# Four-layer graph network on one core: attention walked in batches of four items, v's tiles and k's columns set between the first scores

**Profiler page.** How to read it: one execution, slowest core, us unless ns; L and a number is a source line. 1 busy time by engine, 2 the same in 40 slices (tenths; PEclk the granted TensorE clock), 3 DMA queues, 4 the chain that set the end, 5 groups by cost and what they waited for, 6 DMA issues and landing times.

```text
span 563.0 us, 7873 instructions
## 1 busy us (share of the span) xinstructions
PE 526.3 (93%) x2540; PEld 348.2 (62%) x2540; DVE 393.3 (70%) x963; ACT 226.0 (40%) x473; POOL 270.6 (48%) x258
## 2 busy tenths in 40 slices
PE   7999999999998999998899999998999998999881
PEld 2334344445875555876677888878877885554760
DVE  6996889899988778766665853656327635775647
ACT  2130170005327775466341233234625226775435
POOL 5557566667938765004441651443342653776000
PEclk9999999999999999999999999999999999999996
DMA  6960000000366220315742554222461853100001
GB/s 202 369 224 1 1 0 1 0 0 2 95 235 219 70 57 1 112 57 141 204 141 76 166 168 116 75 67 63 118 190 56 260 165 84 49 1 1 0 1 75
DMA packets 30169, 54.37 MB, mean 97 GB/s; under 512 B 4962, under 2 KB 6446, under 8 KB 29624
## 3 DMA queue, kind: packets, MB, share of 16 engines
q1 hardware_dynamic: 17212, 29.50, 16.8%
q0 software_dynamic: 11696, 18.91, 11.6%
q10 hardware_dynamic: 1228, 5.54, 2.6%
HBM read 51.78 MB, written 2.17 MB: 96 GB/s over the span
## 4 chain that ended last, share of the span: by engine, by line
PE 73%; DVE 8%; POOL 5%; ACT 5%; issue 4%; DMA 4%; SPq 1%; DVEq 0%; POOLq 0%; ACTq 0%
PE bank L533 16%; PE bank L510 11%; PE bank L512 10%; PE bank L511 10%; PE bank L628 5%; PE bank L612 4%; PE bank L603 3%; PE bank L705 3%; PE bank L707 3%; PE bank L706 3%; POOL edge_bias L412 2%; DMA keyb<-edge_keys 2%; POOL wl L369 2%; PE bank L580 1%; PE bank L496 1%
## 5 line engine op out<-in xcount | busy, mean ns | idle before, releaser
L369 POOL TENSOR_TENSOR wl<-wraw,wh 128x512 fp32r<-128x512 f32 (+1 forms) x78 | 104.8, 1361 | 91.0 <-DMA wh<-w 15.4
L533 PE MATMUL bank<-hot 128*128 128x512 bf16 x544 | 121.2, 384 | 5.4 <-DVE hot L1140 5.4
L533 PEld LDWEIGHTS bank<-hot 128*128 128x128 bf16 x544 | 53.1, 99 | 73.7 <-DVE hot L1140 10.4
L412 POOL DMA_INDIRECT edge_bias<-ewn,cell_at x68 | 77.8, 1144 | 38.6 <-DVE cell_at L1134 17.5
L510 PE MATMUL bank<-wh,tl 128*128 128x512 f32 x176 | 70.9, 403 | 0.6 <-POOL wl L369 0.5
L512 PE MATMUL bank<-wh,th 128*128 128x512 f32 x176 | 68.8, 391 | 0.0
L511 PE MATMUL bank<-wl,th 128*128 128x512 f32 x176 | 68.8, 391 | 0.0
L1140 DVE TENSOR_SCALAR hot<-iota,pair_dst,digit 128x1024 bf16<-128x1024 f16 x68 | 42.7, 628 | 0.0
L833 ACT ACTIVATE sp<-sp,peak 128x512 f32<-128x512 f32 x44 | 31.8, 722 | 24.8 <-DVE peak L1280 24.4
L1121 DVE SCALAR_TENSOR_TENSOR eq<-keyb,key,later 128x384 f16<-128x384 f16 (+1 forms) x68 | 41.0, 625 | 0.0
L510 PEld LDWEIGHTS bank<-wh,tl 128*128 128x128 f32 x176 | 33.0, 188 | 11.9 <-issue 4.2
(11 more groups left out here) (202 smaller groups left out, 1068.3 us busy)
## 6 DMA issues: line engine op xcount, KB each, us to landing
wraw<-w SPq DMA_DIRECT2D x26, 256.0 KB
wh<-w POOLq DMA_DIRECT2D x6, 1024.0 KB, 5.9
keyb<-edge_keys ACTq DMA_DIRECT2D x4, 1088.0 KB, 11.7
wh<-w_rel POOLq DMA_DIRECT2D x4, 1024.0 KB, 6.0
wraw<-w_rel SPq DMA_DIRECT2D x16, 256.0 KB
wraw<-w_qkv SPq DMA_DIRECT2D x8, 256.0 KB
wh<-w_o POOLq DMA_DIRECT2D x2, 1024.0 KB, 6.3
wraw<-w_o SPq DMA_DIRECT2D x8, 256.0 KB
```

What stands on the lines that cost most here:

```text
L369: pool.tensor_tensor(wl[n % WSLOTS][:, k, 0:width], wraw[:, q % 3, 0:width], wh[n % WSLOTS][:, k, 0:width], ALU.subtract).then_inc(s["w_lo ...
L412: pool.indirect_dma_start(out=bias_dram, out_offset=bass.IndirectOffsetOnAxis(ap=cell_at[:, c:c + 1], axis=0), in_=ewn[:, c:c + 1], in_off ...
L533: mm = pe.matmul(ps(name)[:], hot[:, slot, 0, i * P:(i + 1) * P], hot[:, slot, 1 + kind, :], start=False, stop=last, skip_group_check=True)
```

**Starting point.**

| | before |
|---|---|
| median of 3 runs | 565.23 us (563.3 to 565.58) |
| the profiled execution's own time | 565.05 us |
| its span in the trace | 563.0 us |
| PE busy | 526.3 us (93%) |
| DVE busy | 393.3 us (70%) |
| ACT busy | 226.0 us (40%) |
| POOL busy | 270.6 us (48%) |
| chain that ended last | PE 73%, DVE 8%, POOL 5%, ACT 5%, issue 4%, DMA 4% |

**Reference program.**

```python
# layer 0: dense masked attention over 512 nodes, 8 heads of 64
bias[dst, src] = edge_weight                      # -1e9 elsewhere, 0 on the diagonal
q, k, v = split(x @ Wqkv.T + bqkv)                # per head
attn = softmax(q @ k.T / sqrt(64) + bias)
h = layer_norm(x + (attn @ v) @ Wo.T + bo)
h = layer_norm(h + h @ W1.T + b1)
x = layer_norm(x + h)
...                                               # layers 1 and 2: graph convolution, relational convolution
# layer 3: attention over the edges, computed dense with log(edge count) as the bias
x1 = layer_norm(h + attention(h) @ Wo)
f  = relu(x1 @ W1 + b1) @ W2 + b2                 # hidden width 256
out = layer_norm(h + layer_norm(x1 + f))
```

**Change tried.** In both attentions the items go in batches of four: PE does four scores, then four transposes of the batch before, then up to two quarters of mix. Transposes get three banks, mix one bank for its first three pairs of heads. In layer 0 the first batch of scores is issued ahead of v's tiles, two of which follow each of the first two batches. In layer 3 only k's column 0 is computed first; the columns 1 and 2 follow the first batch and column 3 the second. POOL does the low part of weight 2 before it issues a load, and those of weights 3 and 4 (before: 4 and 5) between the scalings; the low part of weight 5 comes after them. The hidden product of the last layer goes to its own bank for each half of the rows, so that activation, low part and the next product start by halves. Two of the last four normalisations move from DVE to ACT.

```diff
-            use(("probT", a, m), 4 + m % 2)
+            use(("probT", a, m), 4 + m % 3)
         for p in range(HEADS // 2):
-            use(("mix", a, p), 6 + p % 2)
+            use(("mix", a, p), 7 if p < 3 else 3)
...
-    tiles("v0", 0)
+    tiles("v0", 4)
...
-    tiles("hid3", 0, 2)
+    tiles("hid3", 0, 4)
...
+                if i < T - 2:
+                    eng.wait_ge(normed[9], i + 1)
+                else:
+                    eng.wait_ge(s["end_normed"], i - 1)
...
+            low(2)
             cast(3)
-            low(2)
-            low(3)
             cast(4)
-            cast(5)
-            scale_rows(0, 0, None, {4 + 3 * j: (n, [f]) for j, (n, f) in enumerate((n, f) for n in (4, 5) for f in range(K))})
+            scale_rows(0, 0, None, {7 + 3 * j: (n, [f]) for j, (n, f) in enumerate((n, f) for n in (3, 4) for f in range(K))}, 9)
             pool.wait_ge(s["ld_x"], 16)
             pool.wait_ge(ld_par[1], 16)
             next_residual(0, 1)
+            low(5)
...
-            def attention(a, base):
-                q_done, k_done, v_done = 4 * (a // 3 + 1), 4 * (a // 3 + 1), 4 * (a // 3 + 1)
-                pe.wait_ge(s["q_ready"], q_done)
-                pe.wait_ge(s["k_ready"], k_done)
-                for q in range(ITEMS // 2 + 5):
-                    if q < ITEMS // 2:
+            def attention(a, base, beside):
+                first, v_done = 4 * (a // 3), 4 * (a // 3 + 1)
+                for b in range(BATCHES + 2):
+                    for q in (2 * b, 2 * b + 1):
+                        if q >= ITEMS // 2:
+                            break
+                        if q % T == 0:
+                            pe.wait_ge(s["q_ready"], first + q // T + 1)
+                            pe.wait_ge(s["k_ready"], first + q // T + 1)
                         for part, (left, right) in enumerate(((ql, kh), (qh, kl), (qh, kh))):
                             for m in (2 * q, 2 * q + 1):
                                 p, i, e, hd = item(m)
@@ -604,22 +604,21 @@
                                                start=part == 0, stop=part == 2)
                                 if part == 2:
                                     finish(mm, ("score", a, m))
-                    for t in (2 * q - 4, 2 * q - 3):
+                    if b < 2:
+                        beside(b)
+                    for t in range(4 * b - 4, 4 * b):
                         if 0 <= t < ITEMS:
                             pe.wait_ge(s["scaled"], base + t + 1)
                             begin(("probT", a, t))
                             for j in range(T):
                                 mm = pe.transpose(ps(("probT", a, t))[:, j * P:(j + 1) * P], sp[t % SP][:, j * P:(j + 1) * P], ident[:])
                             finish(mm, ("probT", a, t))
-                    last = HEADS // 2 - 1
-                    quarters = [(p, j) for p in range(last) for j in range(T) if q == 4 * p + 6 + j]
-                    if q == 4 * last + 6:
-                        quarters = [(last, j) for j in range(T)]
+                    quarters = [(p, j) for p in range(HEADS // 2) for j in range(T) if min(2 * p + 3 + j // 2, BATCHES + 1) == b]
                     for p, j in quarters:
                         name = ("mix", a, p)
                         if j == 0:
-                            wait_freed(pe, ("probT", a, PAIR * p + PAIR - 2))
-                            wait_freed(pe, ("probT", a, PAIR * p + PAIR - 1))
+                            for t in range(PAIR * p + PAIR - 3, PAIR * p + PAIR):
+                                wait_freed(pe, ("probT", a, t))
                             if p == 0:
...
-            rows("v0", 2, lambda i: None)
+
+            def value_tiles(b):
+
+                if b == 0:
+                    w_ready(2)
+                for i in (2 * b, 2 * b + 1):
+                    begin(("v0", i))
+                    finish(product(("v0", i), t_tile(i), w_tile(2)), ("v0", i))
+
             pe.wait_ge(s["ld_ident"], 16)
-            attention(0, 0)
+            attention(0, 0, value_tiles)
...
-            columns("k3", 17, lambda i: None)
-            attention(3, ITEMS)
+
+            def key_column(f):
+
+                begin(("k3", f))
+                finish(product(("k3", f), w_tile(17, f), t_tile()), ("k3", f))
+
+            def key_columns(b):
+
+                if b == 0:
+                    key_column(1)
+                    key_column(2)
+                else:
+                    key_column(3)
+
+            w_ready(17)
+            key_column(0)
+            attention(3, ITEMS, key_columns)
...
-            half_columns("hid3", 19, 2, 4, h, 7, {0: 2, 1: 3})
+            w_ready(19)
+            for part in range(2):
+                cut = slice(2 * P * part, 2 * P * (part + 1))
+                turned(4, 2 * part)(0)
+                turned(4, 2 * part + 1)(0)
+                for f in range(2):
+                    name = ("hid3", 2 * part + f)
+                    begin(name)
+                    for k in range(K):
+                        weight_h, weight_l = w_tile(19, f)(k)
+                        target = ps(name)[:, 0:2 * P]
+                        pe.matmul(target, weight_l, th[:, k, cut], start=k == 0, stop=False)
+                        pe.matmul(target, weight_h, tl[:, k, cut], start=False, stop=False)
+                        mm = pe.matmul(target, weight_h, th[:, k, cut], start=False, stop=k == K - 1)
+                    finish(mm, name)
+                    if part == 0:
+                        turn(4, h, 7, 2 + f)
             w_ready(20)
             pe.wait_ge(s["add2_ready"], 4)
             for i in range(T):
                 name, cut = ("f3", i), slice(i * P, (i + 1) * P)
                 bias(name, 0)
                 finish(product(name, lambda k: (hidh[:, k, cut], hidl[:, k, cut]), w_tile(20), 2, start=False,
-                               ready=(lambda k: pe.wait_ge(s["hidl_ready"], 8 + k + 1)) if i == 0 else None), name)
+                               ready=(lambda k: pe.wait_ge(s["hidl_ready"], 8 + i + k + 1)) if i % 2 == 0 else None), name)
...
+            def attention(a, base, beside):
+                def exponent(m):
+
+                    wait_freed(act, ("score", a, m))
+                    c = base + m
+                    act.activation(sp[m % SP][:], sp[m % SP][:], ACT.Exp, bias=peak[:, c:c + 1], scale=-1.0,
+                                   accum_out=total[:, c:c + 1]).then_inc(s["exped"], 1)
+
+                def even_row(t):
+
+                    p, i, e, hd = item(t)
+                    if hd >= 4:
+                        wait_full(act, ("mix", a, p - 2))
+                    wait_full(act, ("probT", a, t))
+                    frees(act.copy(probT[:, hd % 4, :, i * P:(i + 1) * P],
+                                   ps(("probT", a, t))[:].rearrange("p (j n) -> p j n", j=T)), ("probT", a, t))
+
+                for b in range(BATCHES + 1):
+                    if b >= 5 and b % 2:
+                        mixed(a, (b - 5) // 2)
+                    if b < BATCHES:
+                        exponent(4 * b)
+                    if b == 1:
+                        exponent(4 * b + 1)
+                        beside(b)
+                    if b:
+                        even_row(4 * b - 4)
+                    if b < BATCHES and b != 1:
+                        exponent(4 * b + 1)
+                    if b:
+                        even_row(4 * b - 2)
+                    if b < BATCHES:
+                        exponent(4 * b + 2)
+                        exponent(4 * b + 3)
+                    if b == 0:
+                        beside(b)
+                for p in range(2, HEADS // 2):
+                    mixed(a, p)
...
+            def half_hidden(part, f):
+
+                name, cut = ("hid3", 2 * part + f), slice(2 * P * part, 2 * P * (part + 1))
+                wait_full(act, name)
+                frees(act.activation(hidden[:, f, cut], ps(name)[:, 0:2 * P], ACT.Relu, bias=cols[:, 16 + f:17 + f]), name)
+                wait_freed(act, name)
+                act.copy(hidh[:, f, cut], hidden[:, f, cut]).then_inc(s["hidh_ready"], 1)
+
             turned(4, 2)
+            half_hidden(0, 0)
             turned(4, 3)
-            for f in range(2):
-                wait_full(act, ("hid3", f))
-                frees(act.activation(hidden[:, f, :], ps(("hid3", f))[:], ACT.Relu, bias=cols[:, 16 + f:17 + f]), ("hid3", f))
-                wait_freed(act, ("hid3", f))
-                act.copy(hidh[:, f, :], hidden[:, f, :]).then_inc(s["hidh_ready"], 1)
+            half_hidden(0, 1)
+            half_hidden(1, 0)
+            half_hidden(1, 1)
             deviation(8, 0, h[:, 0, :])
             for i in range(1, T):
                 deviation(8, i, h[:, i, :])
+                if i >= 2:
+                    normalise(9, i - 2)
...
+                def odd_row(t):
+
+                    p, i, e, hd = item(t)
```

(106 more changed lines are left out.)

**Outcome.** Slower: a run takes 1.4% more time than it did.

| | before | after |
|---|---|---|
| median | 565.13 us (10 runs) | 573.16 us (10 runs, 569.67 to 576.43) |
| ratio | | 1.0145, 95% interval 1.011 to 1.0179 |
| span of the profiled execution | 563.0 us | 570.0 us |
| PE busy | 526.3 us | 524.6 us |

The forecast was 557.0 us. The traced executions took 565.05 and 571.73 us, so their spans are 7.0 us apart where the medians are 8.0. The two traces, cut at points that both have, show where the 7.0 us came and went. A stage's entry is the growth of (after minus before) from one point to the next.

A forecast was written before the change was run, and what follows sets the result against it. The prediction took PE as almost the only limit where the change acts, with DVE setting the pace at the very end. Attentions save 5.0 us, the end 3.2 us: 565.2 - 5.0 - 3.2 = 557.0 us, range 552 to 561.5 us.

The forecast's parts named there:

- the gain it expected of the attentions: Attentions of layers 0 and 3: 6.2 - 1.7 - 1.5 - 1.2 + 3.2 = 5.0 us saved.
- idle time of 2.4 us filled: Layer 0 attention: PE's idle 1.81 and 0.59 us is filled by work on v's tiles.
- The late start: Layer 0 attention: first score waits for k's first low part, at about 159.6 us, so PE starts 1.7 us later.
- allowance for fewer switches: Both attentions: half as many PE switches between scores, transposes and mix save 3.2 us; no row isolates it.
- start-up gap of 3.12 us: Layer 3 attention: PE idle at the start; some 1.5 us, waiting for k's first low part, stays.
- Filling the gaps: Both attentions: work on v's tiles and three columns of k moves into PE's idle gaps, together 6.2 us, not all gained.
- The end: End of layer 3: last product by halves and two normalisations off DVE, together 3.2 us saved.
- Starting the last product by halves: End of layer 3: the product waiting from 542.36 to 544.44 us starts at once, 2.1 us sooner.
- Two normalisations moved to ScalarE: Last norm, where DVE sets the pace: two normalisations of 0.55 us leave it, 1.1 us saved.
- The rival: Attentions: bank limits make PE wait 1 us in each of 16 batches, switches worth nothing, 576 us; slower by over 0.5%: 0.03.

**Why the prediction was wrong.**

The main cause: the change makes GpSimd compute the four low parts of weight 5 (what its rounded high part leaves over) in one run right behind attention 0, instead of one at a time during it. VectorE sums edge counts at that very time, and 2.5 us later than it used to, since the low part of the third pair of mix products was put ahead of the sum. VectorE's first add, 0.69 us when GpSimd is still, took 5.35 us; PE waited 4.07 us for the value queued behind the sum and then ran 6.14 us, at half clock, on a tile that takes 3.37 us at full clock. With GpSimd alone made to wait until the sum was done, the kernel took 566.0 us instead of 573.2; with the sum alone put back ahead, 567.0 us. In the kernel before, the two reorderings alone cost 5.3 us at the median and GpSimd's alone 3.5 us.

- **The step that failed.** The prediction priced the batches, the work on v and k between the scores, and the end. GpSimd's new order it did not mention, and so put at nothing. It had no term for the stage behind attention 0, which grew by 7.20 us while the whole span grew by 7.0. That missing term is the step that failed first; the gain it expected of the attentions, below, is the second. The reorderings of GpSimd and VectorE were in the diff, and the profile before showed the same adds at 1.21 to 1.64 us beside GpSimd's residual adds and 0.69 us elsewhere.
- **Adds side by side.** The Trainium skill, "SBUF — State Buffer", section "Who interferes with whom", says that a VectorE instruction with two SBUF inputs contends with a GpSimd instruction that reads SBUF. The traces agree: the adds of two SBUF tensors take 1.6 us or more beside GpSimd's adds and 0.69 us alone. The same page of the Trainium skill, section "Summary: rules for kernel authors", says that the one that comes second is blocked until the first has finished. Here one add was held over several of GpSimd's instructions, 5.35 us against about 1.3 us for one of them, so the measurement goes further.
- **Attention, layer 0.** Forecast: idle time of 2.4 us filled and switches of PE between kinds of work saved, with 1.7 us lost because the first score waits for k's low part. Measured: the walk from the first work on v or scores to the last mix takes 59.25 instead of 61.47 us, 2.22 us less. None of that is idle time filled: PE's idle time went from 2.39 to 2.58 us. The start is denser, but later PE waits four times, 0.26 to 0.69 us each, for a row minimum, a copy or a scaling. It is busy time that fell, from 59.08 to 56.67 us for the same matmuls. So the allowance for fewer switches, for which the prediction had no row, is the part that paid (no run isolates switches from the rest of the new order). The late start was mis-sized: 3.02 us, as VectorE was 1.29 us behind, 0.93 us of it net from a longer meeting with GpSimd's low parts of weight 2. Net 0.80 us slower (3.02 - 2.22).
- **Attention, layer 3.** Forecast: a gain. Measured: 1.37 us slower. Of the start-up gap of 3.12 us the 1.50 us ahead of the first score stayed, as forecast, and the rest was filled, but GpSimd's order held the load of the last weight, which waits for k's column 3, ahead of the first scaling. Moving k's column 3 back moved that wait with it: GpSimd scaled item 0 at 482.08 us though its factor was there from 472.0 us (the reciprocal of 471.85 us), PE idled 1.87 us and took 3.52 us for the next sixteen transposes instead of 2.04, at half clock and at the pace of GpSimd's scalings. With that load behind item 9 the attention took 2.56 us less and the kernel 571.1 us.
- **The attentions without the couplings.** With the sum put back ahead, weight 5 made to wait for it and the last weight's load issued behind item 9, the kernel took 562.9 us, 0.5% less than the one before and still 5.9 us over the forecast. In that run's trace the two attentions together gain 0.2 us where the forecast had 5.0: PE is busy 4.4 us less (the forecast allowed 3.2 for switches), but idle 0.9 us more, and layer 0 starts 3.2 us later. Filling the gaps was the wrong term, not the switches.
- **The end.** Forecast 3.2 us, measured 1.6. Starting the last product by halves gave 1.17 us, not 2.1: the prediction counted ScalarE's and VectorE's time from 542.36 us as PE's wait, but PE had spent most of it on the bias and the first half of tile 0's product; its own waits there were 0.30 and 0.46 us. Two normalisations moved to ScalarE gave 0.43 us, not 1.1. Each had taken 0.46 us of VectorE's order, a small product of 0.08 us takes its place, and the chain of waits now goes through ScalarE: a normalisation of 0.81 us stands ahead of two deviations, and VectorE waits for the second.
- **The rival.** The prediction's way to slower was a wait in every batch for the single mix bank and the three transpose banks, 576 us. It named nearly the right time for the wrong reason: in both attentions PE's waits for such a copy were 0.7 us each, one in layer 0 and two in layer 3, and the step of 5.6 us for four items is shorter than twice the 2.92 us for two. With the three couplings undone the same batches are faster than the kernel before.
- **What stays open.** Why one add on VectorE is held over a whole run of GpSimd's in some executions and takes turns with them in others was not tried. The late start in layer 0 was not tested by a run of its own; the first score came between 159.7 and 163.8 us in the profiled executions of the kernels that share it.

**What to carry to other kernels.**

When a diff moves work on an engine that is off the path, list what it now runs beside: two-input adds in SBUF on GpSimd and on VectorE slow each other, and a run of them back to back is worse than the same ones spread out. When a producer is moved back, go through every engine's order for a wait on it that stands ahead of unrelated work. Keep PE fed: a wait of some 2 to 4 us can be paid again in clock behind it.

**What the runs showed of the hardware.**

- PE's granted clock fell to 0.50 (1.2 GHz) behind waits of 4.07 us (for about 7 us, 2.8 us lost), of 1.87 us in layer 3 (from 484 to 487 us) and of 1.93 us in the kernel before with GpSimd's order alone. It stayed at 1.00 behind waits of 2.49 us (the kernel before with both orders) and 1.59 us (the changed kernel with the sum put back ahead), so the length of one wait does not decide it. The Trainium skill, "TensorE: Matmul & The Clock Gate", Part 1, has a half-rate state of 1.2 GHz for a TensorE that was idle; the traces agree with that level.
- An int16 add of 128x1024 on VectorE took 0.69 us alone, mostly 1.59 to 1.67 us in turns with GpSimd's adds, and 5.35 us beside a run of them; GpSimd's own four weight adds took 5.45 us then, and 5.54 to 6.38 us in the five runs where they took turns with VectorE's work.
- The kernel with the meeting scatters more from run to run: 569.67 to 576.43 us, against 564.43 to 567.04 us with GpSimd made to wait. Its mean granted clock was 0.978 to 0.986 in all executions, against 0.989 to 0.995, so the stretch at half clock is no accident of the traced one. The kernel before, where the sum meets only the residual adds, scatters as widely, 562.34 to 569.12 us on the chip of that second run, so the scatter is not due to this meeting alone.
